# Order of P's transposes and of the score tiles in an attention stage, and place of the token sums in the last FFN group

## The diff under test

The last block of q's scores (four heads) was one product over all 128 rows with 308 columns, three matmuls; it becomes two row tiles of 64 rows with 154 columns, as in the other blocks. The upper row tiles run one block behind the lower ones, so that the two of a pair write different banks; the last lower block waits for a signal of the first upper one (`sc_upper`), since both write the third bank. The scores signal once a tile instead of twice, and VectorE waits for that before its first maximum. P's blocks 8 and 9 are transposed first, into T2, and the wait for `normed` stands behind them. In the last FFN group the token sums stand behind part 12, and the ending takes out two tiles ahead of the final scale.

```diff
             def scores(i, s, par, to):
-                for t in range(DB - 1):
-                    for n, (a, b) in enumerate(QKV_ORDER):
-                        for k in range(2):
-                            rows, h0 = slice(2 * HD * k, 2 * HD * (k + 1)), SIDE * k + 2 * t
-                            last = nc.tensor.matmul(to[:, 512 * k + 2 * t * S:512 * k + 2 * (t + 1) * S],
-                                                    q[rows, a, t, s * P:(s + 1) * P], kd[rows, b, s, h0 * S:(h0 + 2) * S],
-                                                    start=(n == 0), stop=(n == 2))
-                last.then_inc(sc_prod, 1)
-                for n, (a, b) in enumerate(QKV_ORDER):
-                    last = nc.tensor.matmul(to[:, 1024:1024 + HPB * S], q[:, a, DB - 1, s * P:(s + 1) * P],
-                                            kd[:, b, s, LAST * S:HS], start=(n == 0), stop=(n == 2))
+                upper, lower = ([score_tile(qs[par], s, t, k, to) for t in range(DB)] for k in range(2))
+                for t in range(DB):
+                    if t == DB - 1:
+                        nc.tensor.wait_ge(sc_upper, 2 * i + s + 1)
+                    for n in range(3):
+                        for row_tile, (out_, q_, k_) in enumerate((upper[t - 1][n], lower[t][n])):
+                            last = nc.tensor.matmul(out_, q_, k_, start=(n == 0), stop=(n == 2))
+                            if t == 0 and n == 2 and row_tile == 0:
+                                last.then_inc(sc_upper, 1)
                 last.then_inc(sc_prod, 1)
...
+            def score_tile(q, s, t, k, to):
+                rows, h0 = slice(2 * HD * k, 2 * HD * (k + 1)), head_at(t, 2 * k)
+                c0 = 512 * k + 2 * t * S if t < DB - 1 else 1024 + 2 * k * S
+                return [(to[:, c0:c0 + 2 * S], q[rows, a, t, s * P:(s + 1) * P], kd[rows, b, s, h0 * S:(h0 + 2) * S])
+                        for a, b in QKV_ORDER]
...
-                PT_BLOCKS = ((0, 4), (4, 8), (8, NJ))
-                P_BANKS = (T0, T1, T2)
+                PT_BLOCKS = ((8, NJ), (0, 4), (4, 8))
+                P_BANKS = (T2, T0, T1)
...
                         def transpose_p(n, s):
                             pe.wait_ge(expd, n + 1)
-                            if not (isinstance(n, int) and n == 0):
-                                pe.wait_ge(normed, n)
                             for c, (j0, j1) in enumerate(PT_BLOCKS):
+                                if c == 1 and not (isinstance(n, int) and n == 0):
+                                    pe.wait_ge(normed, n)
...
-                                if j in (0, 4, 8):
-                                    pe.wait_ge(pt_ready, 3 * n + j // 4 + 1)
+                                if j in (0, 4):
+                                    pe.wait_ge(pt_ready, 3 * n + j // 4 + 2)
...
                         def shift_scores(tile, s, banks=sc_ps):
+                            dve.wait_ge(sc_prod, tile + 1)
...
                             for side in range(2):
-                                dve.wait_ge(sc_prod, n + side + 1)
                                 v.tensor_reduce(tops[side], grids[side], AX.X, ALU.max).then_inc(maxd, 1)
...
-                            if n == 14:
+                            if n == sums_after:
                                 token_sums(g, first)
...
-                    group(NG - 1, (NG - 1) % 2)
+                    group(NG - 1, (NG - 1) % 2, sums_after=12)
...
                         if final:
                             take_out(g, 0)
+                            take_out(g, 1)
                             final_scale(g)
                             finish_in_place(g, 0)
-                            for tt in range(1, GT):
+                            finish_in_place(g, 1)
+                            for tt in range(2, GT):
                                 take_out(g, tt)
                                 finish_in_place(g, tt)
```

More of the change, by code:

```diff
@@ L190, in build @@
             T0, T1, T2, Q, O = (psum[:, 512 * n:512 * (n + 1)] for n in range(3, 8))
-            x_in, xt_prod, xt_hi, xt_ready, q_prod, q_hi, q_ready, sc_prod = (sem("a_" + n) for n in (
-                "x_in", "xt_product", "xt_hi", "xt_ready", "q_product", "q_hi", "q_ready", "scores_product"))
+            x_in, xt_prod, xt_hi, xt_ready, q_prod, q_hi, q_ready, sc_prod, sc_upper = (sem("a_" + n) for n in (
+                "x_in", "xt_product", "xt_hi", "xt_ready", "q_product", "q_hi", "q_ready", "scores_product", "scores_upper"))
             ax_hi, ax_lo = sem("a_x_hi"), sem("a_x_lo")
@@ L223, in project_q @@
                 last.then_inc(q_prod, 1)
+            def score_tile(q, s, t, k, to):
[3 more added lines that the diff above has]
+                        for a, b in QKV_ORDER]
             def scores(i, s, par, to):
-                q = qs[par]
                 nc.tensor.wait_ge(q_ready, 2 * i + 2)
-                for t in range(DB - 1):
-                    for n, (a, b) in enumerate(QKV_ORDER):
-                        for k in range(2):
-                            rows, h0 = slice(2 * HD * k, 2 * HD * (k + 1)), SIDE * k + 2 * t
-                            last = nc.tensor.matmul(to[:, 512 * k + 2 * t * S:512 * k + 2 * (t + 1) * S],
-                                                    q[rows, a, t, s * P:(s + 1) * P], kd[rows, b, s, h0 * S:(h0 + 2) * S],
-                                                    start=(n == 0), stop=(n == 2))
-                last.then_inc(sc_prod, 1)
-                for n, (a, b) in enumerate(QKV_ORDER):
-                    last = nc.tensor.matmul(to[:, 1024:1024 + HPB * S], q[:, a, DB - 1, s * P:(s + 1) * P],
-                                            kd[:, b, s, LAST * S:HS], start=(n == 0), stop=(n == 2))
+                upper, lower = ([score_tile(qs[par], s, t, k, to) for t in range(DB)] for k in range(2))
[7 more added lines that the diff above has]
+                                last.then_inc(sc_upper, 1)
                 last.then_inc(sc_prod, 1)
@@ L1265, in spread_sums, with group @@
                         mm(XB[:, :], pick[:, 1, :], colsum, start=True, stop=True).then_inc(cwb, 1)
-                    def group(g, par, first=False):
+                    def group(g, par, first=False, sums_after=14):
                         if first:
```

## The computation

```python
def attention(x, ctx):                       # 16 heads of 32
    q, k, v = (heads(t) for t in (x @ w_q.T, ctx @ w_k.T, ctx @ w_v.T))
    attn = softmax(einsum('bqhd,bkhd->bhqk', q, k) * 32 ** -0.5)
    return merge(einsum('bhqk,bkhd->bqhd', attn, v)) @ w_o.T

def ffn(x):                                  # 512 -> 2048 -> 512
    h = gelu(einsum('btd,hd->bth', x, ternary(W_fc)))
    h = layernorm(h, ln_w, ln_b)
    return einsum('bth,dh->btd', h, ternary(W_proj))

x = x + tanh(g_xattn[0]) * attention(LN(x), ctx)
x = x + tanh(g_ffn[0]) * ffn(LN(x))
```

## Where the time went without the edit

| | |
|---|---|
| median of 3 runs | 795.33 us (794.81 to 795.87) |
| the profiled execution's own time | 795.77 us |
| its span in the trace | 793.9 us |
| TensorE (PE) busy | 764.0 us, 96% of the span |
| VectorE (DVE) busy | 646.9 us, 81% |
| ScalarE (ACT) busy | 472.8 us, 60% |
| GpSimd (POOL) busy | 265.0 us, 33% |
| granted TensorE clock, mean | 0.984 |

### Its profile

One profiled execution on the slowest core, in us unless ns is written; L12 is line 12 of the kernel. 1 busy time (PEld: TensorE's weight loads), 2 busy tenths in 40 slices (PEclk: granted clock), 3 DMA queues, 4 the chain that ended last, 5 costly groups with the idle time before them and its releaser, 6 DMA issues.

```text
span 793.9 us, 14966 instructions
## 1 busy us (share of the span) xinstructions
PE 764.0 (96%) x5610; PEld 438.4 (55%) x5610; DVE 646.9 (81%) x1132; ACT 472.8 (60%) x756; POOL 265.0 (33%) x256
## 2 busy tenths in 40 slices
PE   5888999999999999999999999999999999999995
PEld 4566777777777777544444444444444444444442
DVE  7697888789889888679779789699699698876865
ACT  2378886666666667466376466566555654764651
POOL 2342466756867676404004003021040040202000
PEclk9879999999999999999999999999999999999998
DMA  8158865555554444100102102102003002021011
GB/s 308 54 174 235 230 147 131 155 128 133 119 117 109 81 94 95 27 1 20 34 1 54 53 1 74 33 8 79 19 20 86 0 26 79 0 63 44 0 40 67
DMA packets 112496, 62.33 MB, mean 79 GB/s; under 512 B 97600, under 2 KB 98112, under 8 KB 112448
## 3 DMA queue, kind: packets, MB, share of 16 engines
q1 hardware_dynamic: 112448, 61.69, 29.2%
HBM read 29.69 MB, written 8.39 MB: 48 GB/s over the span
## 4 chain that ended last, share of the span: by engine, by line
issue 50%; POOL 7%; DVE 0%; POOLq 0%
POOL xs L1199 6%; DVE t L1385 0%; POOL grs L1208 0%; POOLq L1149 0%; POOLq L1199 0%; DVE t L1409 0%; POOL g_rs L1192 0%; POOL t L1187 0%; POOLq L1210 0%; POOLq L1197 0%; POOL t L1182 0%; DVE gr L1389 0%; POOLq L1207 0%; POOL t L1185 0%; POOLq L623 0%
## 5 line engine op out<-in xcount | busy, mean ns | idle before, releaser
L1235 PE MATMUL psum<-wt,gw 128*128 128x512 f16 x1024 | 236.7, 379 | 0.0
L1303 ACT ACTIVATE gf<-psum 128x512 f32<-128x512 f32 x128 | 75.6, 590 | 180.8 <-PE psum L1224 175.8
L1235 PEld LDWEIGHTS psum<-wt,gw 128*128 128x128 f16 x1024 | 99.5, 98 | 119.5 <-issue 0.8
L1347 DVE SCALAR_TENSOR_TENSOR gw<-gf,wsc,gw 128x512 f16<-128x512 f32 x128 | 103.1, 805 | 50.8 <-ACT gw L1309 50.7
L1224 PE MATMUL psum<-g_xt_odd,wt 128*128 128x512 f16 x512 | 117.7, 379 | 0.0
L1224 PE MATMUL psum<-g_xt,wt 128*128 128x512 f16 x496 | 114.2, 379 | 0.0
L1309 ACT ACTIVATE gw<-gf,wsc 128x512 f16<-128x512 f32 x128 | 92.4, 722 | 4.4
L813 PE MATMUL psum<-wo,ot 128*128 128x512 f16 x384 | 88.3, 379 | 0.0
L1208 POOL TENSOR_TENSOR grs<-ge,neg_half 128x4 f32<-128x4 f32 x8 | 8.1, 1017 | 238.4 <-DVE ge L1381 238.4
L1224 PEld LDWEIGHTS psum<-g_xt_odd,wt 128*128 128x128 f16 x512 | 50.1, 98 | 60.4
L1355 DVE TENSOR_TENSOR s<-s,gf 128x512 f32<-128x512 f32 x112 | 82.9, 740 | 0.0
(11 more groups left out here) (166 smaller groups left out, 1136.2 us busy)
## 6 DMA issues: line engine op xcount, KB each, us to landing
xs<-x SPq DMA_DIRECT2D x16, 512.0 KB, 4.2
wt<-w_ffn SPq DMA_DIRECT2D x8, 1024.0 KB, 5.4
wc<-w_ffn SPq DMA_DIRECT2D x16, 512.0 KB, 4.5
out<-ob SPq DMA_DIRECT2D x28, 256.0 KB, 2.1
wt<-wk_t SPq DMA_DIRECT2D x1, 1024.0 KB, 5.9
wt<-wq_t SPq DMA_DIRECT2D x1, 1024.0 KB, 8.1
wt<-wv_t SPq DMA_DIRECT2D x1, 1024.0 KB, 11.3
wt<-wo_t SPq DMA_DIRECT2D x1, 1024.0 KB, 13.3
```

The costliest lines, as they stand in the source:

```text
L1235: last = mm(R[tt][:, :], gw[:, a, h, tt * P:(tt + 1) * P], wpr[:, h, :], start=(h == 0 and a == 0), stop=(h == HB - 1 and a == 1))
L1303: a_.activation(gf[:, h % GR], Z[h % NZ][:, :], ACT.Gelu, scale=1.0 / X_SCALE).then_inc(gelu_done, 1)
L1347: v.scalar_tensor_tensor(gw[:, 1, h, :], gf[:, h % GR], wsc[:, h:h + 1], gw[:, 0, h, :], ALU.mult, ALU.subtract).then_inc(gw_ready, 1)
```

## On the chip

Change in run time: -0.53%.

| | before | after |
|---|---|---|
| median of 20 runs | 795.60 us (793.49 to 797.19) | 791.33 us (788.08 to 795.88) |
| ratio, 95% interval | | 0.9947 [0.9935, 0.9960] |
| the profiled execution's own time | 795.77 us | 793.16 us |
| its span | 793.9 us | 791.3 us |
| TensorE busy | 764.0 us | 758.9 us |

What follows compares the result with a forecast made beforehand. TensorE or the chain tied to it was taken to set the time in both places. From 795.3 us, 5.6 for the attention half-steps and 3.8 for the ending were taken off: 785.9 us, between 783.5 and 789.0.

Steps and rivals of the forecast that it cites:

- 0.2 us a half-step: Attention stage: shorter scores and two transposes ahead of o take about 0.2 us from each of 31 half-steps, 6.2 us.
- the fuller ones: Attention half-steps expected to lose part of the 0.2 us gain, so 5.6 us was taken instead of 6.2.
- the 0.29 us of idle time before the reciprocal: VectorE's idle time in a half-step that also ternarizes weights: just enough for a half-step shorter by 0.2 us.
- The shorter scores and the later wait together: Attention half-step: either alone only moves or meets the wait for o; together they take about 0.2 us.
- The scores: Attention half-step: with three more pairs of row tiles, scores end 0.95 us after their start instead of 1.15.
- a fifth: Two of P's transposes, 0.22 of about 1.1 us, fill the time until o is there; eight stay behind it.
- The ending: Last FFN group: sums 3.5 us earlier, scale ready before the last matmul ends; about 787.5 against 791.39, gain 3.8 us.
- The feared wait of 0.5 us in each tile: Rival: TensorE waits on its own `sc_upper` signal, half-steps grow by 0.3 us, about 801 us; slower given 0.03.

Runs made afterwards that it cites:

- the attention part alone: The whole change with the old ending of the last FFN group, so transposes and score tiles only, against the kernel before: 794.60 us, ratio 0.9992 [0.9975, 1.0009].

## Looking back

### Why the prediction was wrong, and where it was right

**The main cause.** The change gained 4.3 us where 9.4 were forecast because, in three places of the attention stage, TensorE's loop is not what ends last. There GpSimd stands 4.4 to 5.8 us for a weight chunk, whose load stands in the DMA queue behind the turns of o and x (their transposes by DMA), and all that hangs on GpSimd is late: VectorE's statistics, and with them o, and the turned x. TensorE's half-steps became 0.2 to 0.3 us shorter, and at these places TensorE only waited longer: they took 10.48, 10.56 and 12.81 us where most others take 8.55. With the load issued ahead of the turns there, and nothing else altered, the changed kernel took 783.11 us instead of 791.33 and the three took 8.55, 8.54 and 8.55. The kernel without the change, but with the same early load, took 792.45 (795.07 without that load), so that the change then gave 9.3 us.

**The failed step.** The prediction took 0.2 us a half-step from one half-step's rows and multiplied: 31 half-steps, 6.2 us, less a little for "the fuller ones". The size was right and the multiplication was not. It holds only where TensorE's loop ends last, and the rows came from one half-step of a stage of almost 300 us. Nineteen of 27 half-steps did become 0.2 to 0.3 us shorter, 5.2 us together, and three gave back 0.60, 0.78 and 3.98. The kernel before already had half-steps of 9.88 and 9.78 us among many of 8.77 to 8.97, in which P's transposes waited 0.8 and 0.9 us for o; and the page of its profile had a row that the prediction left out:

```profile
L723 POOL TENSOR_SCALAR wb<-wc,thr 128x1024 f16<-128x1024 f32 x16 | 45.7, 2858 | 19.6 <-DMA wc<-w_ffn 19.6
```

GpSimd, 33% busy, stood 19.6 us for weight chunks, in four waits (the fourth lies at the end of the stage, where no half-step became longer by more than 0.14 us). An engine with so much idle time looked harmless. But in two of these places the distance from o to the o two half-steps later is the chain's, 18.5 and 18.6 us before and 18.6 and 18.9 after, where TensorE's two half-steps would take 17.6 and now 17.1. And in the third the turned x landed only 0.26 us before TensorE needed it. In all three a faster TensorE could only wait longer.

**Why more than the gain was given back at one place.** In the third place the turn of x took 5.43 us to land where most take 3.0 to 3.2, with two transfers of instructions in its time; TensorE stood 2.47 us and then ran at a granted clock of 0.50 (1.2 GHz), so that 24 matmuls took 4.13 us instead of 2.78. In a second execution, with the attention part alone, the same turn took 5.5 us and TensorE stood 2.56 us, but the granted clock stayed at 1.00 and the 24 matmuls took 2.78: the part of the clock belongs to the one execution. With the early load a late landing costs less: another turn took 4.28 us there, and TensorE did not wait, as the margin was 0.6 us even so. The turn of the third place took 3.05 us in that trace and landed 1.8 us before its use; one of 5.43 would still have come some 0.6 us too late (an estimate: 5.43 - 3.05 - 1.8). How much was won at this place by the earlier chunk, and how much because the slow landing did not come again, is not told apart. That the instruction transfers made the landing late is only read from the traces; it was not tried.

**VectorE's chain.** The prediction said that the 0.29 us of idle time before the reciprocal would just do. It did in most half-steps. In half-steps 10, 16, 22 and 28 (counted from 0) it did not: 8.77, 8.90, 8.95 and 8.97 us before, 8.82, 8.96, 8.97 and 8.97 after. The ternarizing of weights ahead of them takes longer, o comes late and the transposes wait. The three rows, of the changed kernel, are an ordinary one, the slow one, and GpSimd's comparison beside the slow one:

```profile
219.09 1.25 DVE L1019 SCALAR_TENSOR_TENSOR wt<-wc,thr,wb 128x1024 f16<-128x1024 f32 x1
236.19 1.76 DVE L1019 SCALAR_TENSOR_TENSOR wt<-wc,thr,wb 128x1024 f16<-128x1024 f32 x1
235.76 2.87 POOL L726 TENSOR_SCALAR wb<-wc,thr 128x1024 f16<-128x1024 f32 x1
```

In four half-steps at some 0.25 us each this takes about 1 us of gain, and is the part of the shortfall that "the fuller ones" meant. The Trainium skill, "SBUF — State Buffer", Who interferes with whom, says that a VectorE instruction with two SBUF inputs contends with a GpSimd instruction that reads SBUF. The same page of the Trainium skill, Summary: rules for kernel authors, says that the second to issue is then blocked until the first is done. The trace agrees that VectorE is slower beside GpSimd (1.76 us against 1.25), but not that the block lasts to the end: VectorE, which came second, was done at 237.95, and GpSimd by its rough span at 238.63. In the six traces all 24 ternarizings that began 0.43 to 0.70 us into a comparison ended 2.18 to 2.20 us after its start, wherever they had begun, and eight that began 1.08 to 1.70 us into one took 1.27 or 1.28 us. So here VectorE was held until some 0.94 us into the comparison (an estimate: 2.19 less the undisturbed 1.25), a third of its span.

**What was right.** The shorter scores and the later wait together take 0.22 to 0.28 us from a half-step that TensorE sets, where 0.2 was said. That neither pays without the other was argued from the rows, and no run tried one alone. The scores took 0.91 us where 0.95 was said. The ten transposes, put at about 1.1 us, stand in their row with 1.31, and the next matmuls begin 1.15 us behind their start; a fifth is 0.23 to 0.26, so the size held. With the early load in both kernels, half-steps 4 to 30 took 236.1 us without the change and 230.4 with it, 5.7 us less, and 5.6 was said. The ending was forecast at 3.8 us and gave 3.7 in the traces; alone it made the kernel 792.33 us against 795.07. The feared wait of 0.5 us in each tile, of TensorE on its own signal inside the scores, is not in the rows: twelve pairs in 0.91 us, 0.076 a pair, against 0.079 before.

### What to carry to other kernels

Before the loop of the busiest engine is made shorter, take the length of every round of it over the whole stage, and how long each thing that it consumes (another engine's result, a landed transfer) was ready before its first use. A gain per round may be multiplied only by the rounds in which these margins are larger than the gain; where one is near zero, another chain sets the pace, and the cheap step is to find what starts that chain late. Here it was one load behind two others in an in-order queue, with its buffer free 5.5 us earlier.

### What the runs showed that was not expected

- Transposes by DMA took 3.0 to 3.2 us as a rule, but up to 5.5. In six traces, between 70 and 330 us, all 27 that took more than 3.9 us had a transfer of instructions in their time; 84 others had one too and took 3.0 to 3.9. The Trainium skill, "Runtime: NRT & Kernel Launch", Instruction fetch mechanics, says that the sequencers fetch instructions in blocks of 16 KiB through DMA queues of their own, and that this is mostly hidden. The page of the profile agrees on the block for one of its two instruction queues (30 packets, 0.49 MB); the 18 packets of the other hold 0.15 MB, half as much each. If it is these transfers that make a landing late, which no run tried, then they stay hidden only while the transfers beside them have slack.
- With the early load the times also lay closer together: 781.76 to 784.96 us in 5 runs, against 788.08 to 795.88 in 20 of the change without it. Five runs are few; that a chain with no margin spreads the times in this way is a guess.
- The late load was worth almost as much as the change: issued earlier, it gave the changed kernel 8.2 us, and the change gave 4.3 us without the earlier load and 9.3 with it.
